# A two-attention, two-mixture layer on eight cores: full fp32 products in place of high and low parts, and a new order of the queues

### Which function is being tuned?

```python
x = x + attn_a(layernorm(x), ...)   # chunked retention, 16 heads of 16, ternary weights
x = x + ffn(layernorm(x), ...)      # top-2 of 8 experts, then an output product
x = x + attn_b(layernorm(x), ...)   # causal linear attention
x = x + ffn(layernorm(x), ...)      # the same mixture again
# x is 1024 x 256, float32
# ffn: logits = x @ router_w + router_b; gates from the top 2 of the softmax
#      expert_out = gelu(x @ expert_w[e] + expert_b[e])          8 experts, 256 x 256 each
#      combined = sum_e gates[e] * expert_out[e];  y = combined @ out_w + out_b
# attn_b: q, k, v = x @ wq.T, x @ wk.T, x @ wv.T, split in heads of 16
#      q = (q @ fq1_w.T + fq1_b) * (q @ fq2_w.T + fq2_b)         k likewise, with fk
#      o = inter-chunk part + masked part in chunks of 64; o = rmsnorm(o) * norm_w;  y = o @ wo.T
```

### What was edited?

The products of the second attention (keys, own queries, values) and the output product of the mixture take fp32 operands whole: `a_t`, `b_t`, `wb_f`, `wv_f` and `wout_f` replace the pairs of high and low parts. ScalarE's copies of activations out of PSUM stay and now write fp32. VectorE's `lo_a`, `lo_b`, `folded_lo` and `values_lo` and ScalarE's `values_hi` are gone, and `mixture_hi` and `mixture_lo` keep the router's part only. `acc` gets a buffer of its own. The second fold waits for ScalarE's copy of the first. The lists of all four compute engines are put in a new order. The diff, cut to its core:

```diff
-        wb_hi = sb("wb_hi", [P, KH, 5 * D], F32R)
-        wb_lo = sb("wb_lo", [P, KH, 5 * D], F32R)
+        wb_f = sb("wb_f", [P, KH, 4 * D])
+        b_t = sb("b_t", [P, D])
-        wout_hi = sb("wout_hi", [P, KH, D], F32R)
-        wout_lo = sb("wout_lo", [P, KH, D], F32R)
+        acc = sb("acc", [P, KH, D])
-        a_hi = sb("a_hi", [P, D], F32R)
-        a_lo = sb("a_lo", [P, D], F32R)
+        a_t = sb("a_t", [P, D])
...
             def mix_out(u):
                 since(pe, f_ahi, u + 1)
...
-                if u < NT - 1:
-                    since(pe, f_alo, u + 1)
-                for i, (h, w) in enumerate(((a_hi, wout_hi), (a_hi, wout_lo), (a_lo, wout_hi))):
-                    if i == 2 and u >= NT - 1:
-                        since(pe, f_alo, u + 1)
-                    for k in range(KH):
-                        last = pe.matmul(mixed(u), h[:, P * k:P * k + P], w[:, k, :],
-                                         start=(k == 0 and i == 0), stop=(k == KH - 1 and i == 2))
+                    last = pe.matmul(mixed(u), a_t[:, P * k:P * k + P], wout_f[:, k, :], start=(k == 0),
+                                     stop=(k == KH - 1))
                 last.then_inc(f_y, 1)
...
-            def project_b(to, col, u=None):
-                for i, (h, w) in enumerate(((b_hi, wb_hi), (b_hi, wb_lo), (b_lo, wb_hi))):
-                    if i == 2 and u == NT - 1:
-                        since(pe, k_lo, u + 1)
-                    for k in range(KH):
-                        last = pe.matmul(to, h[:, P * k:P * k + P], w[:, k, col:col + D],
-                                         start=(k == 0 and i == 0), stop=(k == KH - 1 and i == 2))
+            def project_b(to, w, col):
+                for k in range(KH):
+                    last = pe.matmul(to, b_t[:, P * k:P * k + P], w[:, k, col:col + D], start=(k == 0), stop=(k == KH - 1))
                 return last
```

The start of TensorE's list and a stretch of VectorE's, as examples of the new order:

```diff
             turn_h(0)
-            warm_up(4)
+            warm_up(5)
             project(0)
             turn_h(1)
-            warm_up(4)
+            turn_h(2)
             project(1)
+            state_products(0)
+            turn_qk(0)
+            turn_qk(1)
             sum_magnitudes(1)
-            turn_h(2)
-            turn_qk(0)
-            state_products(0)
+            turn_h(3)
+            state_products(1)
+            project(2)
             fold(0)
...
-            scores(0)
-            project(3)
             turn_qk(3)
-            state_products(3)
+            scores(1)
+            turn_h(4)
             heads(0)
-            turn_h(4)
-            scores(1)
```

```diff
-            folded_lo(1)
             mask(0, 0)
+            mask(0, 1)
             expert_differences(0)
+            add_state(3)
             expert_differences(1)
-            mask(0, 1)
-            router_differences()
-            add_state(3)
+            lo_h(4)
             expert_differences(2)
-            lo_h(4)
...
-            lo_a(5)
-            norm_x(7)
+            residual_f(5)
             marks(6)
             gate(6)
-            lo_b(4)
+            norm_x(7)
+            stats_b(5)
             combine(6, 1)
```

More of the change, by code:

```diff
@@ L508, in _ @@
             root_x(2)
+            norms(3)
+            biased_x(2)
             decayed_q(4)
@@ L519, in _ @@
             root_b(1)
+            root_x(4)
+            decayed_q(7)
+            biased_x(4)
             keys(0)
-            root_x(4)
-            biased_x(4)
+            norms(5)
             root_b(2)
-            norms(5)
             keys(1)
+            root_x(5)
             biased_x(5)
-            root_x(5)
+            norms(6)
             root_b(3)
-            decayed_q(7)
-            norms(6)
             root_x(6)
-            biased_x(6)
-            root_b(4)
             keys(2)
             norms(7)
+            root_b(4)
+            biased_x(6)
             root_x(7)
+            root_b(5)
             keys(3)
-            root_b(5)
+            keys(4)
             biased_x(7)
-            keys(4)
             keys(5)
@@ L798, in _ @@
             gelu(0, 2)
-            tanh(0)
[L800 to L804, removed]
+            mixture_hi()
+            gelu(0, 3)
+            evac_qT(5)
+            hi_z(2)
+            hi_h(6)
+            squares_o(2)
+            tanh(0)
             hi_x(1)
+            evac_qkv(6)
             first_share(0)
-            hi_z(2)
-            evac_qkv(6)
             gelu(1, 0)
             gelu(1, 1)
+            gelu(1, 2)
+            squares_o(3)
+            hi_z(3)
+            gelu(1, 3)
+            hi_a(0)
             hi_h(7)
-            hi_a(0)
-            gelu(1, 2)
-            gelu(1, 3)
             evac_qT(6)
@@ L837, in _ @@
             gelu(3, 1)
+            gelu(3, 2)
             tanh(3)
             hi_a(2)
-            gelu(3, 2)
             gelu(3, 3)
             first_share(3)
+            squares_o(5)
+            hi_z(5)
             hi_b(1)
-            hi_z(5)
-            squares_o(5)
             hi_x(4)
-            hi_b(2)
[L848 to L852, removed]
+            gelu(4, 0)
+            tanh(4)
+            gelu(4, 1)
+            gelu(4, 2)
+            hi_a(3)
+            gelu(4, 3)
+            first_share(4)
+            hi_b(2)
             hi_z(6)
             squares_o(6)
-            gelu(4, 2)
-            gelu(4, 3)
             hi_x(5)
-            hi_b(3)
+            squares_o(7)
+            hi_z(7)
+            gelu(5, 0)
             tanh(5)
-            gelu(5, 0)
             gelu(5, 1)
             hi_a(4)
+            gelu(5, 2)
+            hi_b(3)
             first_share(5)
-            gelu(5, 2)
-            squares_o(7)
-            hi_z(7)
             hi_x(6)
@@ L1331, in _ @@
             inter(2)
+            heads(2)
+            router(0)
             turn_h(6)
-            heads(2)
             scores(3)
@@ L1336, in _ @@
             project(6)
-            experts(1, 0)
-            router(1)
             project_out(2)
             sums(2)
+            router(1)
+            experts(1, 0)
             experts(1, 1)
-            state_products(6)
+            turn_qk(6)
             experts(1, 2)
-            turn_a(0)
-            turn_h(7)
-            turn_qk(6)
-            experts(1, 3)
-            mix_out(0)
             inter(3)
             heads(3)
+            experts(1, 3)
+            turn_a(0)
+            state_products(6)
+            sums(3)
+            mix_out(0)
+            turn_h(7)
             scores(4)
             turn_x(2)
+            project_out(3)
             project(7)
             experts(2, 0)
-            sums(3)
-            project_out(3)
+            experts(2, 1)
             router(2)
-            experts(2, 1)
+            turn_qk(7)
             experts(2, 2)
+            inter(4)
+            heads(4)
             turn_a(1)
-            turn_qk(7)
             experts(2, 3)
@@ L1382, in _ @@
             scores(6)
+            mix_out(2)
+            sums(5)
+            turn_b(1)
+            project_out(5)
             turn_x(4)
             project_k(1)
-            state_b(0)
+            router(4)
             experts(4, 0)
-            project_out(5)
-            turn_b(2)
-            router(4)
-            sums(5)
             experts(4, 1)
-            turn_a(3)
-            project_k(2)
-            mix_out(3)
-            inter(6)
-            heads(6)
             experts(4, 2)
             experts(4, 3)
+            state_b(0)
+            turn_a(3)
+            inter(6)
+            turn_b(2)
+            mix_out(3)
+            heads(6)
+            scores(7)
             turn_x(5)
+            project_k(2)
             sums(6)
             project_out(6)
-            scores(7)
+            state_b(1)
             router(5)
-            turn_b(3)
-            state_b(1)
             experts(5, 0)
+            inter(7)
+            heads(7)
             experts(5, 1)
@@ L1684, in combine @@
                                          in1=acc[:, (e + 1) % 2, :], op0=ALU.mult, op1=ALU.add).then_inc(f_acc, 1)
-            def lo_a(u):
-                since(dve, f_ahi, u + 1)
-                if u == LAST:
-                    for k in range(KH):
-                        half = slice(P * k, P * k + P)
-                        dve.wait_ge(f_ahi, u + 1 + k)
-                        dve.tensor_tensor(a_lo[:, half], (TF, KB)[k][:, 0:P], a_hi[:, half].bitcast(F32),
-                                          ALU.subtract).then_inc(f_alo, 1)
-                    return
-                dve.tensor_tensor(a_lo[:], TF[:, 0:D], a_hi[:].bitcast(F32), ALU.subtract).then_inc(f_alo, 1)
             def residual_f(u):
@@ L1826, in _ @@
             mean_h(0)
-            variances(0, 1)
             mean_magnitude(0)
             scaled_weights(0)
-            value_scales(0, 1, 0)
-            centred(0)
+            variances(0, 1)
             clipped_weights(0)
             clipped_weights(1)
```

(293 more changed lines are left out.)

256 lines of the change are left out of this document (98 added, 158 removed).

### What does the profiler show before the change?

One profiled execution on the slowest core, in us unless ns is written; L12 is line 12 of the kernel. 1 busy time (PEld: TensorE's weight loads), 2 busy tenths in 40 slices (PEclk: granted clock), 3 DMA queues, 4 the chain that ended last, 5 costly groups with the idle time before them and its releaser, 6 DMA issues.

```text
span 188.4 us, 4321 instructions; the slowest of 8 cores (185.8 to 188.4 us)
## 1 busy us (share of the span) xinstructions
PE 171.3 (91%) x1532; PEld 147.4 (78%) x1532; DVE 152.1 (81%) x426; ACT 86.8 (46%) x215; POOL 65.2 (35%) x94
## 2 busy tenths in 40 slices
PE   7789956599999999999999999999999999999793
PEld 7779856488787888878979897789878877878682
DVE  0689999967997998999999998988978887815562
ACT  2088899428746624647244135153331433252250
POOL 5002389964695113323332135114124121210200
PEclk9999999759999999999999999999999999999999
DMA  6899994000000000000000000000000000000000
GB/s 165 168 310 292 307 295 162 3 0 3 0 2 3 0 5 0 0 3 0 0 5 2 3 0 0 3 0 0 5 0 0 0 0 3 0 5 0 0 0 28
DMA packets 4116, 8.36 MB, mean 44 GB/s; under 512 B 512, under 2 KB 1920, under 8 KB 3840
## 3 DMA queue, kind: packets, MB, share of 16 engines
q1 hardware_dynamic: 4096, 8.10, 14.5%
HBM read 7.96 MB, written 0.13 MB: 43 GB/s over the span
## 4 chain that ended last, share of the span: by engine, by line
PE 53%; DVE 22%; issue 14%; ACT 3%; DMA 3%; POOL 3%; DVEq 0%; SPq 0%; POOLq 0%; ACTq 0%
PE EX L1148 18%; PE KB L1210 6%; PE TT L1037 4%; PE EX L1014 4%; DVE wout_f L1683 3%; DMA wqkv_f<-in_wqkv 3%; PE TT L1186 3%; PE GB L1262 2%; DVE we_lo L1769 2%; PE GB L973 2%; PE TT L1090 2%; PE TT L1025 1%; DVE we_f L1747 1%; DVE pr L1563 1%; POOL we_f L427 1%
## 5 line engine op out<-in xcount | busy, mean ns | idle before, releaser
L1683 DVE SCALAR_TENSOR_TENSOR wout_f<-hb,gates,wout_f 128x256 f32<-128x256 f32 x62 | 31.6, 509 | 4.9 <-ACT wout_f L687 1.4
L679 ACT ACTIVATE hb<-EX 128x512 f32<-128x512 f32 x35 | 20.7, 595 | 26.1 <-PE EX L1148 26.0
L1148 PE MATMUL EX<-we_hi,x_hi 128*128 128x512 f32 x70 | 24.0, 424 | 0.7 <-issue 0.5
L1148 PE MATMUL EX<-we_lo,x_hi 128*128 128x512 f32 x70 | 22.1, 396 | 0.0
L1148 PE MATMUL EX<-we_hi,x_lo 128*128 128x512 f32 x70 | 22.0, 395 | 0.0
L1148 PEld LDWEIGHTS EX<-we_hi,x_lo 128*128 128x128 f32 x70 | 13.1, 188 | 3.2
L1148 PEld LDWEIGHTS EX<-we_lo,x_hi 128*128 128x128 f32 x70 | 13.1, 188 | 3.1
L374 POOL TENSOR_TENSOR wqkv_f<-qk,lam_k 128x256 f32<-128x256 f32 x7 | 5.6, 793 | 24.5 <-ACT lam_p L565 14.0
L1148 PEld LDWEIGHTS EX<-we_hi,x_hi 128*128 128x128 f32 x70 | 11.4, 189 | 2.8 <-issue 1.9
L406 POOL TENSOR_TENSOR rs_f<-var_f,mhalf 128x1 f32<-128x1 f32 x9 | 5.5, 612 | 22.5 <-DVE var_f L1617 22.5
L1014 PE MATMUL EX<-qT,kT 32*128 32x128 f32 x128 | 10.2, 302 | 2.8 <-DVE state_a L1551 2.8
(11 more groups left out here) (272 smaller groups left out, 486.4 us busy)
## 6 DMA issues: line engine op xcount, KB each, us to landing
we_f<-in_wexp SPq DMA_DIRECT2D x2, 1024.0 KB, 14.6
wqkv_f<-in_wqkv SPq DMA_DIRECT2D x2, 384.0 KB, 5.1
rw<-in_rows SPq DMA_DIRECT2D x1, 644.0 KB, 16.7
xs<-in_x SPq DMA_DIRECT2D x1, 640.0 KB, 9.7
sbd<-in_wlast SPq DMA_DIRECT2D x2, 256.0 KB, 7.6
kT<-in_wlast SPq DMA_DIRECT2D x2, 256.0 KB, 8.6
c<-in_cst SPq DMA_DIRECT2D x1, 266.5 KB, 6.7
xs<-in_x SPq DMA_DIRECT2D x1, 256.0 KB, 7.3
```

The source lines that it names most:

```text
L679: act.activation(hb[:, g, :], EX[:, g % 2, :], ACT.Gelu_apprx_tanh).then_inc(f_gelu, 1)
L1148: last = pe.matmul(EX[:, g % 2, :], h[:, P * k:P * k + P], w[:, k, group(g)], start=(k == 0 and i == 0), stop=(k == KH - 1 and i == 2))
L1683: dve.scalar_tensor_tensor(out=acc[:, e % 2, :], in0=h, scalar=gates[:, e:e + 1], in1=acc[:, (e + 1) % 2, :], op0=ALU.mult, op1=ALU.add).t ...
```

### What were the times without the change?

| what | value |
|---|---|
| median of 3 runs | 190.42 us (188.93 to 192.29) |
| the profiled execution's own time | 190.17 us |
| its span on the slowest core | 188.4 us |
| busy in the span: TensorE, VectorE, ScalarE, GpSimd | 171.3, 152.1, 86.8, 65.2 us |
| TensorE busy from 26 to 36 us | 4.35 us of 10 |
| TensorE busy from 40 to 160 us | 116.8 us of 120 |
| TensorE and VectorE busy from 140 to 150 us | 9.34 and 8.83 us of 10 |
| GpSimd busy from 30 to 40 us | 10.00 us of 10 |
| mean granted TensorE clock of the cores | 0.982 to 0.991 |
| the part for the low halves: `lo_b`, `lo_a`, `folded_lo` on VectorE | 413 ns x8, 418 ns x8, 1210 ns x2 |
| `wout_lo` and the values' `wb_lo` on VectorE | 683 and 681 ns, once each |

### What did the forecast say?

TensorE was taken to bound the kernel from 40 to 160 us. From 190.4 us, 4.6 for products was added and 3.5 (start), 1.3 (clock) and 1.8 (tail) taken off: 188.4, or 188.2 with the new order; range 185.0 to 192.0.

### Faster or slower?

Slower: a run takes 0.85% more time than it did.

The changed kernel takes 191.56 us (median of 10 runs, 190.94 to 192.56) against 190.12 us before (10 runs, 188.93 to 192.29). The ratio is 1.0085, with a 95% interval of 1.0061 to 1.011: slower by under one per cent, and clear of its uncertainty. The ratio leaves out one of the ten runs before, 192.29 us, which fell in a slower state of the chip. The time lies in the stated range, but it moved the other way.

The account below looks back on a forecast made before the run.

Parts of the forecast that it names:

- the stated range: Whole kernel: the predicted time was to lie between 185.0 and 192.0 us.
- 4.6 us more for the dearer TensorE products: TensorE: 29 products turned from three-part into full ones, 0.16 us more each, add 4.6 us, nearly all on the path.
- 3.5 us at the start: Start, ahead of the second mask: folded low parts go and both masks precede the expert differences, 3.5 us off.
- half a chance that a half-speed stretch goes: Start: if TensorE idles less, its half-speed stretch of some 5.4 us goes, about 2.6 us; 1.3 at even odds.
- 1.8 us in the tail: Tail: waits for low parts and VectorE's crowded chain around 140 to 147 us shrink, 1.5 to 2 us, counted as 1.8.
- 0.2 us from the order: Whole kernel: the new order saves a little more of TensorE's remaining gaps, taking 188.4 to 188.2 us.
- The price of a product: TensorE: a full product of 256 columns takes 0.87 us, a three-part one of six matmuls 0.71 us.
- nearly all of it lies on the path: TensorE: nearly all of the 4.6 us that the 29 full products add moves the end of the kernel.
- busy 116.8 of 120 us: From 40 to 160 us: TensorE's busy time, taken to mean that dearer products move the end by about their cost.
- next to nothing in the middle: Dense middle: most of the VectorE work removed, about 11 us in all, was held to be off the path there.
- the new order brings the start forward: Start: both masks now precede the two expert differences of 1.27 and 1.10 us, part of the 3.5 us taken off.
- The way to the other side that was named: Start held by GpSimd or DMA loads: nothing won there, 4.6 us in full, 1 us back, 194 us; no separate chance given.

### Why was the prediction wrong?

The forecast was a gain of 2.2 us: 4.6 us more for the dearer TensorE products, and 6.8 us back, of which 3.5 us at the start, 1.3 us for half a chance that a half-speed stretch goes, 1.8 us in the tail and 0.2 us from the order. The kernel became 1.4 us slower. **The main cause: the 29 full products cost 2.4 us on the path, and the saved work and the new order together gave only 1.0 us back.** With the new order kept and the 29 products done as six fp32r matmuls each, on high parts alone, the kernel takes 189.17 us: 1.0 us under the kernel before (190.12 us; 1.3 us by the ratio) and 2.4 us under the changed kernel (191.56 us; 2.8 us by the means). **So the step that failed is the 6.8 us to be won, of which 1.0 us was there.** The cost of the products was set too high as well, 4.6 us against 2.4 us. The two errors have opposite signs, and that the time still lies in the stated range is luck.

In the order of the kernel before, the same pair takes 188.20 us short and 190.74 us in full. The products thus cost 2.5 us there too (3.0 us by the means). The saved VectorE and ScalarE work alone gives 2.1 us (190.33 to 188.20 us), and the new order loses 0.8 us (190.74 to 191.56 us) to 1.0 us (188.20 to 189.17 us). Taken singly, neither of these last two differences is clear of its uncertainty, but they agree with each other.

- **The price of a product was right in a row of them.** It is 0.87 us for a full one against 0.71 us for six matmuls, read from the state products that already ran in full, and measured at 0.87. The Trainium skill, "FP8 and Floating Point Precision", "TensorE Precision Notes", has true fp32 as four passes through the array, high and low parts in every pairing. The trace agrees that it is dearer than three passes, but by 0.87 / 0.71 = 1.2 only, where four passes against three would give 1.33, an estimate from that page.
- **That nearly all of it lies on the path was wrong.** By this price 29 x 0.155 = 4.5 us were to come. TensorE's busy time in these products rose by 3.2 us in the new order and 3.7 us in the order before (medians of the cores), and its last instruction came 2.8 us later in either. The shortfall lies mostly at the end: up to the experts of tile 7 the full products had cost 1.7 us in the new order and 2.0 us in the order before, with 16 of the 29 done (2.5 us by the price); the 13 behind cost another 1.0 us and 0.9 us (2.0 us by the price). The forecast had taken "busy 116.8 of 120 us" for "sets the end". That a full engine is not always the one that is waited for shows in the changed kernel: TensorE is busy 20.00 of 20 us from 60 to 80 us and 9.81 of 10 us from 80 to 90 us, and yet the chain that ended last is mostly VectorE's expert sums and routing from 75.6 to 88.8 us:

```profile
75.67 0.44 DVE we_f L1660
...
79.64 1.22 DVE pr L1531
...
82.45 0.47 DVE acc L1651
...
85.63 0.98 DVE oh L1630 x2
...
88.76 0.38 PE EX L1000 x2
```

- **That dropping the low parts wins 3.5 us at the start was wrong.** The low parts of the folded weights were to free VectorE for the first masks, and TensorE's first heads product waits for the second of them. With the low parts gone and the order kept (short products), the first mask began 1.5 us earlier (29.4 against 30.9 us, medians of the cores), but the second was done only 0.8 us earlier (34.9 against 35.7 us). The second mask needs the decay that GpSimd multiplies, and the expert difference that VectorE runs between the two masks lasted longer beside that instruction: 1.84 us before, 2.46 us without the low parts, against 0.68 us apart from it in the changed kernel. The kernel before, its slowest core:

```profile
30.88 2.37 POOL L452 TENSOR_TENSOR decay<-decay,c 128x1024 f32<-128x1024 f32 x1
31.96 1.84 DVE L1747 TENSOR_TENSOR we_f<-we_f,sbd 127x512 f32<-127x512 f32 x1
```

  and the kernel with short products in the order before, core 2:

```profile
30.48 2.37 POOL L448 TENSOR_TENSOR decay<-decay,c 128x1024 f32<-128x1024 f32 x1
30.99 2.42 DVE L1704 TENSOR_TENSOR we_f<-we_f,sbd 127x512 f32<-127x512 f32 x1
```

- **That the rest of the gain lies in the tail and next to nothing in the middle was the wrong way round.** With the saved work alone, in the order before, the experts of tile 0 began 0.5 us earlier, those of tile 3 1.8 us (88.5 against 90.2 us), those of tile 7 2.7 us (138.3 against 141.0 us), and the last instruction ended 2.9 us earlier. So the tail gave 0.2 us where 1.5 to 2 us had been taken, and the middle 2.2 us.
- **That the new order brings the start forward was wrong.** The two masks do stand ahead of the expert differences, but they were done at 35.1 instead of 35.7 us. The first heads came at 37.8 instead of 35.7 us; most of that is work put ahead of them, as heads and second scores were both done at 38.9 instead of 38.5 us. Two moves were not followed. VectorE's state update went behind a decay mask that now runs beside GpSimd's (3.41 instead of 1.57 us), and the second fold went behind the scores that wait for this update. Undoing either one takes the time back to about that of the kernel before: with the fold ahead of the scores the kernel takes 190.15 us, with the state update ahead of the mask 190.31 us, against 191.56 us. Their ratios to before, 0.9993 and 0.9995, lie clear of 1.0085 (each interval ends at or below 1.0035). Either leaves the first heads at 37.2 to 37.4 us and gains most on the slowest core: with the fold ahead its span fell by 1.4 us on average, that of the middle core by 0.7 us.
- **That the half-speed stretch goes, at even odds, was wrong.** It stayed, right behind a stretch in which TensorE had been busy 0.62 of 4 us. On the slowest core the granted clock was 0.50 from 31 to 37 us, where it had been 0.50 from 35 to 41 us before. A second stretch, near 14 us, came on three cores. The profiled core has 7.26 us of TensorE work from 10 to 20 us and a mean granted clock of 0.83 there; before, 9.10 us and 1.00:

```profile
10.00:20.00 10.00, 7.26 (x47) 6.64 (x46) 7.72 (x22) 6.67 (x20) 2.56 (x2) 0.83 0.99 294
```

  Two moves are likely behind this hole: the first normalised tile is ready at 12.6 instead of 10.5 us, as VectorE clips weights first, and one group of warm-up products is gone. This dip was not tried by itself.
- **The way to the other side that was named** (a start held by GpSimd or the loads, 194 us) came true in part. The loads ended no later than before (the queues were busy 0.63 and 0.21 of the time from 28 to 30 and 30 to 32 us, 0.81 and 0.28 before), so they did not hold it. GpSimd did take part: beside its instructions VectorE's decay mask took 3.41 us and a normalisation 1.48 us (0.47 us elsewhere), and the chain that ended last runs on GpSimd for most of 26.0 to 34.9 us. But the cost of 4.6 us that was to come in full came to 2.4 us. No run took GpSimd's instructions away from VectorE's, so what this meeting costs in the end is not shown.

What stays open is where the new order loses its 0.8 to 1.0 us. Full products in the order before reach the experts of tile 3 at 88.6 us and those of tile 7 at 140.3 us; in the new order it is 90.6 and 140.9 us, and the last instruction ends at 183.7 and 185.3 us. So the lag shrinks in the middle and grows again in the tail. Part of the first is work moved ahead of tile 0. No run took either stretch apart.

### What carries over to other kernels?

Dropping the low parts trades VectorE work for TensorE passes: price both along the chain, tile by tile, and do not take a busy share near 100% as proof that an engine sets the pace there. Work that is taken off VectorE brings an instruction forward only as far as the next thing it meets, here a long instruction of GpSimd. When all queues are reordered, look in each for an item that fills a known gap and now stands behind the wait that made it, and for large VectorE and GpSimd instructions that now meet. When two orders are compared, first see whether the same work stands ahead of the item that is timed. A gap of a few microseconds on TensorE can cost twice, as the work behind it may run at half the clock on some core (the second fold took 3.6 us there and 1.95 us at full speed), and the slowest core is the metric.

### What did the runs show of the hardware?

- A VectorE product of two SBUF tensors (128x1024) took 1.57 us before, 1.21 us with full products in the order before, and 3.41 us beside GpSimd's own of the same size. It ended at 29.71 us, 1.09 us after GpSimd's had ended (28.62 us), as if it had stood still until then. With the state update put ahead of it, it began 1.37 us after GpSimd's instead of 0.25 us, took 2.29 us and again ended 1.08 us after GpSimd's. The Trainium skill, "SBUF — State Buffer", "SBUF: two separate sides", has the pair of ports that VectorE and GpSimd share as an exclusive lock, on which the loser blocks fully. The ends measured here agree with that. So does GpSimd's next instruction, which took 2.25 us and ended 1.12 us after VectorE's; one of the same size (128x512) took 1.27 us at 32.4 us.
- The half-speed clock is a matter of single cores. In one profiled execution of the changed kernel the granted clock from 33 to 36 us was 0.50 on three cores, 1.00 on one and between them on four. The same program ran from 187.4 to 190.2 us on the eight cores, and the lowest mean clocks (0.973) were those of the two slowest cores.
- A full fp32 product of 2 x 128 rows and 256 columns took 0.865 us in a row of two, six fp32r matmuls of the same size 0.715 us: 1.21 times.
